# The residual sum of the output projection moved from VectorE to ScalarE and GpSimd

## The diff under test

For the sequences 0 to 6, ScalarE copies each projected half from the bank `work` to a new SBUF tile `out_sb`, and GpSimd adds the tile to the residual. TensorE, before it writes `work` again, waits for the copy (`out_ok`) and no longer for the sum (`x1_ok`). VectorE waits for the sums where the second layer normalisation begins. The last sequence's two sums stay on VectorE.

```diff
+        out_sb = sb("out_sb", [P, S])
 # GpSimd
+            def add_out(b, half):
+                wait(pool, out_ok, 2 * b + half + 1)
+                wait(pool, resid_ok, b + 1)
+                r = resid[:, one(b), 2 * half:2 * half + 2, :].rearrange("p b t d -> p (b t) d")
+                pool.tensor_tensor(r, out_sb[:, :].rearrange("p (t d) -> p t d", t=2), r, ALU.add).then_inc(x1_ok, 1)
...
                     split_qk(i + 1, 0)
                     split_qk(i + 1, 1)
+                if live(i, B) and live(i - 1, B):
+                    add_out(i - 1, 0)
+                    add_out(i - 1, 1)
 # ScalarE
+            def take_out(b, half):
+                wait(act, wo_mm, 2 * b + half + 1)
+                wait(act, x1_ok, 2 * b + half)
+                act.copy(out_sb[:, :], work[:, :]).then_inc(out_ok, 1)
...
+                        if live(i - 1, B) and (g, t) in ((3, 4), (3, 12)):
+                            take_out(i - 1, int((g, t) == (3, 12)))
 # VectorE
-                            if (g, t) in ((3, 5), (3, 13)):
-                                take_x1(i - 1, int((g, t) == (3, 13)))
                         if not live(i, B):
                             if (g, t) == (0, 0):
+                                dve.wait_ge(x1_ok, 2 * B - 2)
                                 take_stats(0, range(T), bn2_ok)
 # TensorE
-                                wait(pe, x1_ok, 2 * i - 2)
+                                wait(pe, out_ok, 2 * i - 2)
...
-                        wait(pe, x1_ok, 2 * i - 1)
+                        wait(pe, out_ok, 2 * i - 1)
                         turn_attn(i - 1, 1)
```

More of the change, by code:

```diff
@@ L145, in cond_transformer_block @@
         rows_turned, cols_ok, mod_mm, mod_step = sem("rows_turned"), sem("cols_ok"), sem("mod_mm"), sem("mod_step")
+        out_ok = sem("out_ok")
         hidden_mm, hidden_rows_ok = sem("hidden_mm"), sem("hidden_rows_ok")
```

## The computation

```python
xn = layernorm(x, ln1_w, ln1_b); xn = xn * (1.0 + scale_a) + shift_a      # per sequence
q, k, v = heads(xn @ wq + bq), heads(xn @ wk + bk), heads(xn @ wv + bv)
attn = softmax(q @ k.T / sqrt(16))
x = x + ((attn @ v) @ wo + bo)            # the residual sum that the change moves
xn = layernorm(x, ln2_w, ln2_b); xn = xn * (1.0 + scale_f) + shift_f
x = x + (gelu(xn @ w1 + b1) @ w2 + b2)
```

## Where the time went without the edit

| what | value |
|---|---|
| time, median of 3 (lowest to highest) | 712.92 us (712.64 to 713.15) |
| the profiled execution's own time | 713.03 us |
| its span | 711.2 us |
| busy: TensorE (PE) | 685.9 us, 96% |
| busy: VectorE (DVE) | 480.6 us, 68% |
| busy: ScalarE (ACT) | 448.5 us, 63% |
| busy: GpSimd (POOL) | 276.4 us, 39% |
| chain that ended last | PE 80%, DVE 12%, issue 5%, others 1% or less each |
| residual sums of the projection (DVE) | 16, of 680 ns at the median |
| mean granted TensorE clock | 0.976 of full speed |

### Its profile

The page is one execution under the profiler, slowest core; times in us unless marked ns, Lnnn a source line. Parts: engine busy times, 40 slices in busy tenths (PEclk is TensorE's granted clock), DMA queues, the critical chain, the costliest instruction groups (busy, mean ns, idle before and its releaser), DMA issues.

```text
span 711.2 us, 13953 instructions
## 1 busy us (share of the span) xinstructions
PE 685.9 (96%) x4269; PEld 414.5 (58%) x4269; DVE 480.6 (68%) x902; ACT 448.5 (63%) x857; POOL 276.4 (39%) x247
## 2 busy tenths in 40 slices
PE   8899999999999999999999999999999999999997
PEld 7644354444444444445444444433388999999996
DVE  4487978888888797887888878787234355535410
ACT  3325777677768767777776877776854554455442
POOL 6582072052225207306213421300065466655653
PEclk9857999999999999999999999999999999999999
DMA  5745321222112221222212221110000000000001
GB/s 194 197 89 190 83 55 47 53 60 67 47 45 58 65 57 45 48 64 57 56 45 49 67 64 47 46 47 3 1 1 1 30 31 29 0 29 29 29 0 60
DMA packets 25144, 38.94 MB, mean 55 GB/s; under 512 B 6646, under 2 KB 10012, under 8 KB 25116
## 3 DMA queue, kind: packets, MB, share of 16 engines
q1 hardware_dynamic: 22812, 32.55, 18.0%
q10 hardware_dynamic: 2304, 6.03, 2.3%
HBM read 8.67 MB, written 4.19 MB: 18 GB/s over the span
## 4 chain that ended last, share of the span: by engine, by line
PE 80%; DVE 12%; issue 5%; ACT 1%; POOL 1%; SPq 1%; DVEq 0%; DMA 0%; POOLq 0%; ACTq 0%
PE work L974 13%; PE pv L1041 13%; PE scores L974 13%; PE shifted L1077 12%; PE scores L1059 9%; DVE neg_max L872 8%; PE shifted L1284 6%; PE pv L1284 3%; PE scores L1284 3%; PE work L1030 2%; PE scores L987 1%; PE work L992 1%; DVE stats L724 1%; DVE resid L762 1%; PE work L1013 1%
## 5 line engine op out<-in xcount | busy, mean ns | idle before, releaser
L872 DVE TENSOR_REDUCE neg_max<-scores 128x1 f32<-128x512 f32 x512 | 328.2, 682 | 84.5 <-PE scores L1059 82.3
L607 ACT ACTIVATE probs<-shifted 128x512 f32<-128x512 f32 x504 | 279.6, 599 | 77.6 <-PE shifted L1077 75.0
L1059 PE MATMUL scores<-k_stack,q_stack 48*128 48x512 f32 x512 | 201.9, 475 | 13.1 <-DVE neg_max L872 11.2
L1077 PE MATMUL shifted<-q_stack,k_stack 50*128 50x512 f32 x504 | 195.3, 459 | 0.1
L1077 PEld LDWEIGHTS shifted<-q_stack,k_stack 50*128 50x128 f32 x504 | 80.8, 186 | 126.3 <-ACT probs L607 106.1
L1041 PE MATMUL pv<-probs,v_ones 128*32 128x512 f32 x1024 | 137.3, 608 | 0.3 <-ACT probs L607 0.2
L502 POOL TENSOR_TENSOR q_stack<-probs,q_stack 128x512 fp32r<-128x512 f32 x64 | 82.8, 1298 | 102.8 <-ACT probs L701 97.7
L1059 PEld LDWEIGHTS scores<-k_stack,q_stack 48*128 48x128 f32 x512 | 82.7, 192 | 36.3 <-DVE neg_max L872 32.0
L698 ACT ACTIVATE q_stack<-scores,b_now 128x512 fp32r<-128x512 f32 x64 | 44.1, 690 | 86.8 <-PE scores L974 86.8
L367 POOL TENSOR_TENSOR rstd<-mean_var,eps 128x4 f32<-128x4 f32 x16 | 3.2, 201 | 168.6 <-DVE mean_var L730 168.6
L739 DVE TENSOR_SCALAR xhat<-resid,mean_var,rstd 128x256 f32 (+1 forms) x36 | 36.6, 1079 | 25.0 <-POOL rstd L369 25.0
(11 more groups left out here) (202 smaller groups left out, 1133.6 us busy)
## 6 DMA issues: line engine op xcount, KB each, us to landing
q_stack<-q_hi SPq DMA_DIRECT2D x128, 64.0 KB, 2.2
k_stack<-k_hi SPq DMA_DIRECT2D x124, 64.0 KB, 2.2
q_stack<-q_lo SPq DMA_DIRECT2D x64, 64.0 KB, 2.2
k_stack<-k_lo SPq DMA_DIRECT2D x64, 64.0 KB, 2.2
out_dram<-resid ACTq DMA_DIRECT2D x8, 512.0 KB, 2.6
resid<-in_x_dram SPq DMA_DIRECT2D x1, 3072.0 KB, 10.2
probs<-in_L_cond_w_dram SPq DMA_DIRECT2D x2, 1024.0 KB, 7.2
resid<-in_x_dram ACTq DMA_DIRECT2D x1, 512.0 KB, 3.6
```

The source lines that it names most:

```text
L607: act.activation(probs[:, kt % 2, h, :], bank[:, :], ACT.Exp, scale=float(HD) ** -0.5).then_inc(exp_ok, 1)
L872: dve.tensor_reduce(neg_max[:, g % 2, col:col + 1], score_bank(g, t)[:, :], AX.X, ALU.max, negate=True).then_inc(max_ok, 1)
L1059: pe.matmul(score_bank(g, t)[:, :], q_stack[rows, g, pair, P * qt:P * qt + P], k_stack[rows, g, pair, :], start=True, stop=True).then_inc( ...
L1077: pe.matmul(shifted_bank(i, slot, t)[:, :], k_stack[rows, slot, pair, P * kt:P * kt + P], q_stack[rows, slot, pair, :], start=True, stop=T ...
```

## Timing with the edit

New time over old: 0.9953, so close to no change.

| | before | after |
|---|---|---|
| median time | 712.64 us (5 runs, 712.49 to 713.15) | 709.26 us (5 runs, 709.13 to 710.03) |
| profiled execution, its span | 713.03 us, 711.2 us | 709.13 us, 707.3 us |
| busy PE, DVE | 685.9 us, 480.6 us | 684.2 us, 473.4 us |
| busy ACT, POOL | 448.5 us, 276.4 us | 455.2 us, 294.3 us |
| chain that ended last: PE, DVE, issue | 80%, 12%, 5% | 79%, 13%, 5% |

The changed kernel is faster by 0.5%: ratio 0.9953, 95% interval 0.9938 to 0.9967, which is 3.38 us by the medians. Its slowest run lies 2.5 us under the fastest run of before. The predicted 710.8 us had the direction right, but the gain was larger than its range of 709.6 to 712.6 us allowed.

A forecast was written before the change was run, and what follows sets the result against it. TensorE, busy 96% of the span, was taken to bound the kernel. Seven waits of 0.34 us give 2.4 us, less a little for shorter or returning waits: 712.92 - 2.1 = 710.8 us, range 709.6 to 712.6 us.

The forecast's parts named there:

- the only place that pays: At the sequence end, the next sequence's first score matmul waits for tile 14's maximum, 0.34 us of idle TensorE.
- the first half's sum is off the path: After tile 5: the sum shows no wait of TensorE behind it.
- 9.5 us off it: On VectorE: the change takes away 14 sums of 0.68 us, 9.5 us, nearly all off the path.
- the whole 0.34 us goes: Before the next sequence's first score matmul: without the second half's sum, TensorE's 0.34 us of idle time disappears entirely.
- before TensorE is through with tile 15: At the sequence end: without the sum, tile 14's maximum ends near 314.95, ahead of TensorE's end of tile 15.
- seven said: At the sequence ends: seven places with the wait give 7 x 0.34 = 2.4 us.
- waits that might be shorter or come back: For sequences with a shorter wait or one returning at the next bank, a little was taken off, leaving 2.1 us.
- 0.25 us later: Exponential behind the projection: ScalarE's 0.58 us copy fits the 1.20 us idle time but for some 0.25 us.
- 1.3 us: GpSimd's adds: 1.3 us, where its list has nothing else; TensorE no longer waits for them.
- The loss that the prediction feared: Copies delay exponentials by 0.58 us, TensorE waits for the ring: 714.0 us, or 714.5 us; slower by over 0.2%: 0.07.

## Looking back

### Why the gain was larger than predicted

**The main cause.** The kernel won 3.38 us because VectorE's second residual sum of each sequence no longer stands between the maxima of tiles 13 and 14. The first score matmul of the next sequence needs the bank that the maximum of tile 14 frees, and what TensorE does behind it follows that maximum. With that sum alone moved the kernel took 709.10 us; with the first half's sum alone moved, 712.83 us; with a reduction of the same length put into the emptied place, 712.99 us; the kernel before took 712.74 us beside them. This is shown by runs.

**Where the time was to be won: right.** The prediction named this wait as the only place that pays, and said that the first half's sum is off the path. Both held. VectorE's busy time fell by 7.2 us in all (480.6 to 473.4 us), where the prediction had taken 9.5 us off it; the first half's share of that gained nothing.

**The price of one wait: the step that failed.** The prediction took the 0.34 us of idle TensorE before the late matmul as what one wait costs, and said that "the whole 0.34 us goes". Each sequence became 0.59 us shorter (292.61 to 289.68 us over five). The loss is seen between two steps of TensorE that stand on either side of the wait: the score matmul of tile 15, and the turn of the values behind it (`pv_sb` transposed into the bank `work`). First the kernel before:

```profile
314.76 0.50 PE L1059 MATMUL scores<-k_stack,q_stack 48*128 48x512 f32 x1
...
315.60 0.18 PEld L1059 LDWEIGHTS scores<-k_stack,q_stack 48*128 48x128 f32 x1 [0.66 <-DVE neg_max L872]
315.60 0.50 PE L1059 MATMUL scores<-k_stack,q_stack 48*128 48x512 f32 x1 [0.34 <-DVE neg_max L872]
...
315.80 0.49 PE L1077 MATMUL shifted<-q_stack,k_stack 50*128 50x512 f32 x1
...
316.23 0.66 PE L1030 MATMUL work<-ident,pv_sb 128*128 128x128 f32 x4
```

Then the changed kernel, where the score matmul of tile 15 starts at 312.64 and these rows follow it (PEld is the loading of a matmul's weights):

```profile
312.89 0.18 PEld L1077 LDWEIGHTS scores<-k_stack,q_stack 48*128 48x128 f32 x1
312.98 0.41 PE L1077 MATMUL scores<-k_stack,q_stack 48*128 48x512 f32 x1
...
313.09 0.49 PE L1095 MATMUL shifted<-q_stack,k_stack 50*128 50x512 f32 x1
...
313.51 0.66 PE L1048 MATMUL work<-ident,pv_sb 128*128 128x128 f32 x4
```

From tile 15 to the turn it is 1.47 us before (314.76 to 316.23) and 0.87 us after (312.64 to 313.51): 0.60 us less, and the same at all six ends within 0.01 us. Of the 1.47 us TensorE is idle for 0.34 us and so busy for 1.13 us, with the same matmuls that take 0.87 us after the change. The other 0.26 us of the loss is therefore drawn as busy time. Idle time is counted from the end that the profile gives a matmul, and a matmul that is free to go starts ahead of that end: at 312.98, where the one before it is drawn to 313.14. Five of the ends split like this; the sixth has 0.43 us idle and 0.17 us busy, and the same total. Together that is some 1.5 us of busy time, and TensorE's busy time fell by 1.7 us, 685.9 to 684.2 us, with the same 4269 matmuls.

The price could also be read from VectorE. The sum took a slot of 0.60 us, from its start at 314.27 to the next maximum at 314.87. The maximum of tile 14 ended at 315.55 before and at 312.84 after. In both kernels the late matmul's weights begin to load 0.05 us behind that end, and the turn of the values follows 0.68 and 0.67 us behind it. So this chain runs through the maximum of tile 14 with and without the sum, and taking the sum out moved it by the whole slot. The prediction had it that without the sum the maximum ends "before TensorE is through with tile 15", and that what follows hangs on TensorE's own progress. The first is true of the matmul's drawn end, but the next weights could load before it, and they still came right behind the maximum.

The Trainium skill, Perfetto Trace Analysis, section "Identifying the Most-Contended Engine", warns that the busy share of matmuls is a poor measure of how near TensorE is to its limit, because they are pipelined, and its section "Tensor Engine Instruction (MATMUL, LD_WEIGHTS)" says that their end is computed, not observed. This trace agrees: busy time changed by 1.7 us with no matmul more or less.

**How many waits: seven said, six found.** After the last sequence no score matmul follows, so its sum delays none. The waits behind maxima went from 33 to 27. With both sizes mended the prediction's sum is 6 x 0.59 = 3.5 us in place of 7 x 0.34 = 2.4 us. The prediction counted one end too many, which made its sum larger and hid a part of the error in the price. It took off another 0.3 us for waits that might be shorter or come back, which moved it further away: none came back.

**ScalarE: harmless, and cheaper than said.** The prediction let the exponential behind a copy start 0.25 us later. That exponential starts 0.58 us after its shifted-score matmul (310.98 to 311.56), where before it was 0.54 us (313.09 to 313.63). The copy began at 311.08, after 0.77 us of idle ScalarE and while that matmul was still running, and took 0.58 us.

**GpSimd: as said.** The adds took 1.28 us against 1.3 us, after 5.58 us of idle GpSimd, and no engine waited for them. VectorE's maxima kept their mean, 682 ns before and 683 ns after. The loss that the prediction feared, copies that make TensorE wait for the ring of shifted scores, did not come: TensorE's idle time before those matmuls is 0.1 us in both kernels.

### What to carry to other kernels

The idle time printed before a TensorE matmul is not the price of its wait. The price is how much the distance between two of TensorE's steps shrinks, one ahead of the wait and one some matmuls behind it; here it was 0.60 us against 0.34 us. Where an operation of another engine stands in the chain, its slot from start to next start gives the price ahead of a run, as long as the chain still runs through that engine when the operation is gone, as it did here.

Before work is moved to another engine, ask what stands behind it in its own engine's order. Here one number in the order, the sum after tile 14 in place of 13, won 2.9 us of the 3.4 us with no copy, no tile and no semaphore; and 0.68 us of work taken off the same engine eight tiles earlier won nothing.

Count the places where a saving applies by the consumer that waits: the last turn of a loop often has none.

### What was not expected of the hardware

A stall of TensorE can hide in its busy time. In the attention part, at a granted clock of 1.00 (2.4 GHz) in the window from 130 to 490 us, the stretch from the score matmul of tile 15 to the turn of the values holds 1.13 us of busy time and 0.34 us of idle time with the late maximum, and 0.87 us of busy time and none idle without the sum, for the same matmuls.

A chain through another engine can also run on where the profile prints no idle time of TensorE. In the changed kernel the weights of the next sequence's first score matmul began to load at 312.89, 0.05 us behind the maximum of tile 14, as they did in the kernel before, though no idle time is printed before the matmul itself.
